# Two interleaved images in a Fourier layer: sums spread over the blocks, a root chain of 12 steps, the mixes swapped, GpSimd's long operations in two slots

**Profiler page.** One profiled execution on the slowest core, in us unless ns is written; L12 is line 12 of the kernel. 1 busy time (PEld: TensorE's weight loads), 2 busy tenths in 40 slices (PEclk: granted clock), 3 DMA queues, 4 the chain that ended last, 5 costly groups with the idle time before them and its releaser, 6 DMA issues. The chain is left out here.

```text
span 4513.4 us, 54272 instructions
## 1 busy us (share of the span) xinstructions
PE 3473.9 (77%) x18664; PEld 2086.5 (46%) x18664; DVE 2696.1 (60%) x4587; ACT 2367.0 (52%) x3944; POOL 1345.5 (30%) x853
## 2 busy tenths in 40 slices
PE   4925587878787878787778787878787879877659
PEld 1714353535353535353444444444444445434427
DVE  3826575757575757464556666656665665537848
ACT  1925464645454545454545454545454546555638
POOL 3313314141414141313223232323232322114332
PEclk9957798989898989898889998989998999999869
DMA  8831101010101010212111010101010101134498
GB/s 237 271 131 44 50 29 45 31 52 24 52 24 52 24 52 24 79 52 89 48 42 61 24 52 24 52 24 52 24 52 24 52 25 51 48 128 179 129 261 249
DMA packets 235118, 334.16 MB, mean 74 GB/s; under 512 B 38624, under 2 KB 163680, under 8 KB 228720
## 3 DMA queue, kind: packets, MB, share of 16 engines
q1 hardware_dynamic: 198112, 298.44, 19.5%
q10 hardware_dynamic: 28784, 18.44, 1.7%
q0 software_dynamic: 7968, 13.99, 1.2%
HBM read 183.99 MB, written 146.80 MB: 73 GB/s over the span
## 5 line engine op out<-in xcount | busy, mean ns | idle before, releaser
L1181 POOL TENSOR_TENSOR a_y<-a_x,a_stat 128x512 f32<-128x512 f32 x256 | 272.2, 1064 | 1731.2 <-DVEq L1351 1345.7
L1634 PE MATMUL a_result<-a_hidden,a_down 128*64 128x512 f32 x2048 | 572.0, 684 | 203.7 <-DVE a_x L1319 203.7
L1623 PE MATMUL a_wide<-a_yc,a_up_fold 64*128 64x512 f32 x2048 | 608.4, 670 | 70.1 <-ACT a_hidden L1455 68.9
L1455 ACT ACTIVATE a_hidden<-a_wide,a_up_b 128x1024 f32<-128x1024 f32 x512 | 566.8, 1107 | 150.8 <-PE a_wide L1623 150.6
L1338 DVE TENSOR_REDUCE a_stat<-a_sq 128x16 f32<-128x1024 f32 x256 | 311.3, 1216 | 362.9 <-ACT a_sq L1487 362.9
L1613 PE MATMUL a_bank<-a_dft_hi,a_y 128*128 128x128 f32 x2048 | 274.9, 299 | 212.0 <-DVE a_y L1305 212.0
L1468 ACT ACTIVATE a_delta<-a_result,a_down_b 128x512 f32<-128x512 f32 x256 | 175.6, 686 | 471.2 <-PE a_result L1634 471.2
L1442 ACT ACTIVATE a_mag<-a_o 128x512 f32<-128x512 f32 (+1 forms) x272 | 166.2, 611 | 478.5 <-DVE a_y L1305 411.1
L1278 DVE TENSOR_TENSOR a_o<-a_bank,a_mix_b 128x512 f32<-128x512 f32 (+1 forms) x272 | 180.9, 665 | 340.5 <-PE a_bank L1587 333.0
L1580 PE MATMUL a_bank<-a_xf,a_mix_fold 128*128 128x512 f32 (+1 forms) x544 | 304.6, 642 | 99.8 <-ACT a_xf L1435 99.8
L1613 PEld LDWEIGHTS a_bank<-a_dft_hi,a_y 128*128 128x128 f32 x2048 | 263.3, 212 | 250.7 <-DVE a_y L1305 215.8
(11 more groups left out here) (185 smaller groups left out, 6219.8 us busy)
## 6 DMA issues: line engine op xcount, KB each, us to landing
a_x<-rows SPq DMA_DIRECT2D x112, 512.0 KB, 4.3
rows<-a_x SPq DMA_DIRECT2D x112, 512.0 KB, 2.9
box_x<-in_x SPq DMA_DIRECT2D x64, 256.0 KB, 4.2
turned<-box_o SPq DMA_DIRECT2D x64, 256.0 KB, 3.5
a_y<-turned SPq DMA_DIRECT2D x16, 1024.0 KB, 9.5
box_x<-rows SPq DMA_DIRECT2D x16, 1024.0 KB, 24.1
turned<-box_work SPq DMA_DIRECT2D x64, 256.0 KB, 2.0
box_x<-turned SPq DMA_DIRECT2D x64, 256.0 KB, 3.8
```

The lines of the kernel that those rows point to most:

```text
L1181: G.tensor_tensor(rows(y2[:, i % 2]), x[:, row:row + HB], r[:, :, None].broadcast_to([P, HB, C]), ALU.mult).then_inc(s_y2, 1)
L1455: A(hidden[:, i % 2, j], wide[:], ACT.Gelu, bias=up_b2[:, l, j:j + 1]).then_inc(s_hid, 1)
L1623: mm = M(wide[:, half * BANK:(half + 1) * BANK], up_fold[cs, l, j * P:(j + 1) * P], yc[cs, i % 2], start=True, stop=True)
L1634: mm = M(result[half * C:(half + 1) * C, :], down[:, l, j, :], hidden[:, i % 2, j, half * BANK:(half + 1) * BANK], start=j == 0, stop=j == ...
```

**Timings so far.**

- time, median of 3: 4529.1 us (4519.93 to 4529.73)
- the profiled execution: 4515.77 us, span 4513.4 us
- TensorE matmuls busy: 3473.9 us (77%)
- VectorE busy: 2696.1 us (60%)
- ScalarE busy: 2367.0 us (52%)
- GpSimd busy: 1345.5 us (30%)
- granted TensorE clock, mean of the span: 0.903
- granted clock from 900 to 1700 us: 0.92

**Task.**

```python
def _block(x, ln1w, ln1b, ln2w, ln2b, w1, w2, b1, b2, mw1, mb1, mw2, mb2):
    residual = x
    xn = _ln(jnp.transpose(x, (0, 2, 3, 1)), ln1w, ln1b)      # layer norm over 64 channels
    xf = jnp.fft.rfft2(xn, axes=(1, 2), norm='ortho')
    xr, xi = (xf.real, xf.imag)
    o1r = relu(xr @ w1[0] - xi @ w1[1] + b1[0]);  o1i = relu(xr @ w1[1] + xi @ w1[0] + b1[1])
    o2r = o1r @ w2[0] - o1i @ w2[1] + b2[0];      o2i = o1r @ w2[1] + o1i @ w2[0] + b2[1]
    mask = (jnp.abs(o2r) > THR) | (jnp.abs(o2i) > THR)
    xs = jnp.fft.irfft2(complex(o2r * mask, o2i * mask), s=(H, W), axes=(1, 2), norm='ortho')
    x = residual + jnp.transpose(xs, (0, 3, 1, 2))
    xp2 = _ln(jnp.transpose(x, (0, 2, 3, 1)), ln2w, ln2b)
    m = gelu(xp2 @ mw1 + mb1) @ mw2 + mb2
    return x + jnp.transpose(m, (0, 3, 1, 2))
```

**Patch.** Sums: one strip a period, each right after the first slot, instead of two strips in two of four periods; one buffer for the squares instead of two. Root chain: 12 steps instead of 14 (one step of third order and one of second order, rather than three of second order), behind slot 1 of period 1 (mod 4) instead of at its end. Spectrum: TensorE does mix 2 of the chunk before ahead of mix 1; two buffers for the magnitudes, which ScalarE makes after its other work of the slot. Slots of the parts move. GpSimd: `normalise` after slot 0, `next_y` and `fold` in slots 0 and 2. Reloads come at period 3 (mod 4) instead of 0 of the next four.

```diff
-SQ = 2
+SQ = 1
-ROOT_STEPS = 14
+CUBIC = 3.0 / 8.0
+ROOT_STEPS = 12
+REST_SLOTS = (5, 7, 17, 18)
+FORWARD_SLOT, SPECTRUM_SLOT, BACKWARD_SLOT = 19, 23, 43
+NEXT_SLOTS = (47, 48, 51, 53)
 def parts_before(slot):
-    if slot <= 18:
-        return sum(slot > s for s in (2, 4, 16, 17))
-    if slot <= 22:
-        return U_FORWARD + 4 * (slot - 18)
-    if slot <= 41:
-        return U_SPECTRUM + slot - 22
-    if slot <= 45:
-        return U_BACKWARD + 4 * (slot - 41)
-    return U_NEXT + sum(slot > s for s in (45, 46, 50, 52))
+    if slot <= FORWARD_SLOT:
+        return sum(slot > s for s in REST_SLOTS)
+    if slot <= SPECTRUM_SLOT:
+        return U_FORWARD + 4 * (slot - FORWARD_SLOT)
+    if slot <= BACKWARD_SLOT:
+        return min(U_SPECTRUM + slot - SPECTRUM_SLOT, U_BACKWARD)
+    if slot <= NEXT_SLOTS[0]:
+        return U_BACKWARD + 4 * (slot - BACKWARD_SLOT)
+    return U_NEXT + sum(slot > s for s in NEXT_SLOTS)
+def strips_of(r):                      # kind 1: second layer norm, kind 2: first of the next run
+    if (r + 1) % SETS:
+        order = ((1, 0, 3), (2, 0, 2), (1, 1, 1), (2, 1, 0))
+    else:
+        order = ((2, 0, 2), (1, 0, 1), (1, 1, 1), (2, 1, 0))
+    return [(kind, u, lag) for kind, u, lag in order if (has_second(r + 1) if kind == 1 else has_first(r + 7))]
+def strips_at(n, q):
+    r = SETS * n + (q + 2) // 4
+    lag = (1 - q) % 4
+    return [(r, kind, u) for kind, u, at in strips_of(r) if at == lag] if FIRST_ROOT <= r < END_ROOT else []
...
-        mag = sb("mag", [P, 4, 2, C])
+        mag = sb("mag", [P, 2, 4, 2, C])
...
@@ sync queue
-                    if q % 4 == 0:
-                        m, k = (n, q // 4 - 2) if q >= 8 else (n - 1, q // 4 + 2)
+                    if q % 4 == 3:
+                        m, k = (n, q // 4 - 1) if q >= 4 else (n - 1, SETS - 1)
                         if 0 <= m + 1 < RUNS:
                             for u in range(2):
                                 reload(m + 1, k, u)
...
@@ GpSimd (and fold in two halves, one long operation each)
-                    if 0 <= Q + 2 < BLOCKS * RUNS:
-                        normalise(Q + 2)
                     for s in range(4):
                         parts(n, q, s, inverse, other, other, other)
-                    if q % 4 >= 2:
...
-                            next_y(m, k, q % 4 - 2)
+                        if s == 0 and 0 <= Q + 2 < BLOCKS * RUNS:
+                            normalise(Q + 2)
+                        if s in (0, 2) and comes:
+                            if q % 4 == 2:
+                                next_y(m, k, s // 2)
                             if q % 4 == 3:
-                                fold(m, k)
+                                fold(m, k, s // 2)
...
@@ VectorE
                         if j >= 2:
                             dve.wait_ge(s_masked, before + j - 1)
-                            dve.wait_ge(s_mag, before + j - 1)
...
-                    for s in range(1, 4):
+                    parts(n, q, 1, inverse, forward, spectrum, backward)
+                    for strip in strips_at(n, q):
+                        sum_up(*strip)
+                    if q % 4 == 1 and FIRST_ROOT <= r < END_ROOT:
+                        root(r)
+                    for s in range(2, 4):
                         parts(n, q, s, inverse, forward, spectrum, backward)
-                    if q % 4 == 3 and has_second(r + 1):
-                        sum_up(r, 1, 0)
...
...
@@ ScalarE (and magnitude(n, t) as a function of its own)
+                    parts(n, q, 0, other, other, magnitude, other)
+                    for strip in strips_at(n, q):
+                        square(*strip)
                     parts(n, q, 1, inverse, forward, spectrum, backward)
                     if mlp:
                         gelu(Q, 1)
+                    parts(n, q, 1, other, other, magnitude, other)
...
@@ TensorE
                     if i == 0:
                         pe.wait_ge(s_fold, SETS * (n + 1))
                         if n:
-                            pe.wait_ge(s_x, INVERSES * n)
+                            pe.wait_ge(s_x, INVERSES * n - 1)
+                    if i == 2 and n:
+                        pe.wait_ge(s_x, INVERSES * n)
...
                 def spectrum(n, t):
-                    j = t - 1
-                        M(bank[2][:, 0:cols], mix1_fold[:, l], xf[:, 0:cols], ...)
                     j = t - 2
...
+                    j = t - 1
+                        M(bank[2][:, 0:cols], mix1_fold[:, l], xf[:, 0:cols], ...)
                     if t < N_CHUNK:
```

More of the change, by code:

```diff
@@ L944, with squares_before @@
 FIRST_ROOT, END_ROOT = -7, SETS * RUNS - 1
-def squares_before(r, kind, u):
-    n = sum(2 * has_second(m + 1) + 2 * has_first(m + 7) for m in range(FIRST_ROOT, r))
-    return n + (u if kind == 1 else 2 * has_second(r + 1) + u)
+def strips_of(r):
[8 more added lines that the diff above has]
+    return [(r, kind, u) for kind, u, at in strips_of(r) if at == lag] if FIRST_ROOT <= r < END_ROOT else []
+def squares_before(r, kind=None, u=None):
+    n = sum(len(strips_of(m)) for m in range(FIRST_ROOT, r))
+    return n if kind is None else n + [(k, v) for k, v, _ in strips_of(r)].index((kind, u))
 def root_step(nc, dve, step, n, view, j):
@@ L968, in root_step @@
         ins = V.tensor_scalar(r.bitcast(I32), r.bitcast(I32), -1.0, float(RSQRT_GUESS), ALU.mult, ALU.add)
-    elif j % 3 == 2:
+    elif j in (5, 9):
         ins = V.tensor_tensor(total, r, r, ALU.mult)
-    elif j % 3 == 0:
-        ins = V.scalar_tensor_tensor(out=total, in0=total, scalar=-0.5, in1=v, op0=ALU.mult, op1=ALU.mult)
+    elif j == 6:
+        ins = V.tensor_tensor(total, total, v, ALU.mult)
+    elif j == 7:
+        ins = V.scalar_tensor_tensor(out=total, in0=total, scalar=-10.0 / 3.0, in1=total, op0=ALU.add, op1=ALU.mult)
+    elif j == 8:
+        ins = V.scalar_tensor_tensor(out=r, in0=total, scalar=5.0, in1=r, op0=ALU.add, op1=ALU.mult)
+    elif j == 10:
+        ins = V.scalar_tensor_tensor(out=total, in0=total, scalar=-0.5 * CUBIC ** 3, in1=v, op0=ALU.mult, op1=ALU.mult)
     else:
-        ins = V.scalar_tensor_tensor(out=r, in0=total, scalar=1.5, in1=r, op0=ALU.add, op1=ALU.mult)
+        ins = V.scalar_tensor_tensor(out=r, in0=total, scalar=1.5 * CUBIC, in1=r, op0=ALU.add, op1=ALU.mult)
     n[0] += 1
@@ L1148, in _ @@
                                 reload(m + 1, k, u)
+                    if q % 4 == 0:
                         m, k = (n, q // 4 - 1) if q else (n - 1, SETS - 1)
@@ L1194, in next_y, with fold @@
                                     ALU.mult).then_inc(s_y, 1)
-                def fold(n, k):
+                def fold(n, k, half):
                     number, m = SETS * (n + 2) + k, SH if k else SH - 1
-                    pool.wait_ge(s_y, 2 * number + 2)
                     yn, here = y[n % 2], slice(113 - SH * k, 113 - SH * k + m)
                     mirrored = slice(P - here.start, P - here.stop, -1)
[L1201 to L1204, removed]
+                    if half == 0:
+                        pool.wait_ge(s_y, 2 * number + 2)
+                        if k == 0:
+                            G.tensor_copy(yn[:, :, HALF:HALF + 1], upper[:, :, SH - 1:SH])
+                        G.tensor_tensor(yn[:, :, here], yn[:, :, mirrored], upper[:, :, 0:m], ALU.subtract)
+                    else:
+                        G.tensor_tensor(yn[:, :, mirrored], yn[:, :, mirrored], upper[:, :, 0:m], ALU.add
+                                        ).then_inc(s_fold, 1)
                 for n, q in periods():
                     Q = BLOCKS * n + q
-                    if 0 <= Q + 2 < BLOCKS * RUNS:
-                        normalise(Q + 2)
+                    m, k = (n, q // 4 - 1) if q >= 4 else (n - 1, SETS - 1)
+                    comes = -2 <= m and m + 2 < RUNS
                     for s in range(4):
                         parts(n, q, s, inverse, other, other, other)
-                    if q % 4 >= 2:
-                        m, k = (n, q // 4 - 1) if q >= 4 else (n - 1, SETS - 1)
-                        if -2 <= m and m + 2 < RUNS:
-                            next_y(m, k, q % 4 - 2)
+                        if s == 0 and 0 <= Q + 2 < BLOCKS * RUNS:
[3 more added lines that the diff above has]
+                                next_y(m, k, s // 2)
                             if q % 4 == 3:
-                                fold(m, k)
+                                fold(m, k, s // 2)
             @block.vector
@@ L1289, in masks @@
                 def masks(n, j):
-                    m1, before = y[n % 2], N_CHUNK * n
-                    k, kw = chunk(j), first_kw(j)
+                    before = N_CHUNK * n
+                    k, kw, lo, top = chunk(j), first_kw(j), 1 if j < 2 else 0, mag[:, j % 2, :, 0]
                     dve.wait_ge(s_mag, before + j + 1)
-                    if j:
-                        dve.wait_ge(s_masked, before + j)
```

(48 more changed lines are left out.)

**Predicted.** The prediction took TensorE, mostly waiting for others, as the layer's pace-setter. Gains of 25 us less 10 us charged left 15 us a run, over sixteen runs 240 us: 4290 us, between 4150 and 4430 us.

**After the run.** The edit saved 10.5% of the run time.

The changed kernel takes 4046.66 us (4042.18 to 4052.91), against 4524.52 us before in the same comparison: ratio 0.8946, 95% interval [0.8925, 0.8966], 478 us less. The forecast was 4290 us with a range of 4150 to 4430: the direction held, the size was half of the measured one.

What follows compares the result with a forecast made beforehand.

Steps and rivals of the forecast that it cites:

- the pile-up before the backward transform: Before the spectrum's inverse transform: VectorE's root steps and slowed mask operations delay TensorE; 4 us remains, 9 to 10 us a run saved.
- the reload: VectorE stands 84.7 us at its reload, ahead of the residual addition; the reload now comes one block earlier.
- the copy xf: Before the first mix, TensorE waits 70.9 us in about thirteen runs for ScalarE's copy.
- the wait for the residual addition: Before the second MLP product: earlier reload, later addition and unclumped sums save two thirds of 14 us, some 9 us a run.
- the swap of the mixes: In the spectrum: one product between ScalarE's copy and its reader saves 3 to 4 us of 5.4 a run.
- the clock: On TensorE, which ran matmuls at a lower clock after a wait: clock given back saves about 3 us a run.
- new stalls in the spectrum: Sums and root hold VectorE up to 5.5 us during the spectrum, and GpSimd starts inside blocks: 10 us a run charged.
- a way to end slower: Spectrum stalls TensorE one chunk each block, GpSimd stretches mask pairs 1 to 4 us: 28 us a run, 4580 us; slower 0.06.

**Why the prediction was right in direction and half in size.**

The main cause of the 478 us is the place of ScalarE's squares and of VectorE's sums and root in their queues. Before, each square stood, in ScalarE's program, behind the copy of the MLP result, which waits for a TensorE product, which waits for VectorE's residual addition; VectorE stood 362.9 us before its sums of squares. Moving only the squares ahead of that copy took 254 us off (ratio 0.9438); placing squares, sums and root as the change does, and nothing else of it, took 377 us off (0.9172); spreading the sums over the periods but leaving them at the end took 101 us (0.9777). Putting all three back into the changed kernel cost 311 us. The rest of the change adds about 98 us to the 377, from 4144.6 to 4046.66; without the new places of squares, sums and root it gives 167 us (4524.52 to 4357.78), so part of what it does is also done by them.

The step that failed is the account of where the waits come from. The forecast took the waits one by one (the pile-up before the backward transform, the reload, the copy xf) and had no term for VectorE's wait for squares behind the copy of the MLP result. Moving only the squares took off 254 us, more than the 240 us of the whole forecast.

Point by point, per run of the layer (16 runs):

- That the long wait before the backward transform would shrink to 4 us, giving 9 to 10 us: it went from 212.0 to 62.6 us in all, 9.3 us a run. Right in size. The new slots, which the forecast named beside the moved root, were not needed for it: with squares, sums and root moved alone it is 52.4 us. And with the old places of these and all the rest of the change it is 62.2 us. Either part suffices.
- That the wait for the residual addition would give 9 us: 203.7 to 71.9 us, 8.2 us a run. Right in size, half right in its reason. The forecast named the sums that no longer clump, but also the earlier reload; with the old reload times and the squares, sums and root moved it was already 76.7 us, while VectorE still waited 97.6 us for reloads (94.2 before). With the earlier reload and the old places it was 172.5 us.
- That the swap of the mixes would give 3 to 4 us: the wait for ScalarE's copy xf did vanish, from 99.8 to 0.6 us, 6.2 us a run, but the swap was not needed for most of it. With the old order in the changed kernel 12.7 us of it return and the kernel is faster by 19 us (4027.59 against 4046.66 us). With squares, sums and root moved alone, and the old order, 20.4 us were left; with their old places and the rest of the change, 0.6. So in this change the swap has no gain to its name, and the step failed; what it does alone in the kernel before was not run.
- That the clock would give 3 us: TensorE's own time in the layer fell by 78 us (2940.86 to 2863.08), 4.9 us a run. Too small by 2 us.
- That new stalls in the spectrum would cost 10 us, the term of the sum that was furthest off: the two waits that grew, for VectorE's o2 and at the start of the spectrum, did so by 77 us in all (26.8 to 70.6 and 13.8 to 47.3), 4.8 us a run. With squares, sums and root moved alone the charge was nearly right: the waits inside the spectrum other than for xf grew by 127 us net, 7.9 us a run (13.8 to 94.0 at its start, 0.9 to 55.2 for ScalarE's output of the first mix, 26.8 down to 19.3 for o2). So it is the rest of the change that brings this cost down; which part of it does was not run.
- Not in the sum at all: the waits for ScalarE's gelu (68.9 to 40.9 us), the two before the forward transform for VectorE's x and g (31.7 and 26.2, of which none is left), and before the transposes (20.9 to 13.3), together 5.8 us a run. The forecast put them at nothing and gave no reason.

The terms then measure 9.3 + 8.2 + 6.2 + 4.9 + 5.8 - 4.8 = 29.6 us a run, 474 us over 16 runs, against the 470 us by which the layer is shorter; the forecast had 25 - 10 = 15. The page of before had the missing cause in VectorE's row with 362.9 us of waiting for squares. It feeds several of TensorE's waits, not all: with the squares alone moved, the wait for the residual addition fell from 203.7 to 125.6 us, that for xf from 99.8 to 59.2 and that for the gelu from 68.9 to 37.9, but that before the backward transform only from 212.0 to 200.8.

The forecast also named a way to end slower, GpSimd stretching more of VectorE's mask operations. It was half there: their mean is 803 ns before and after (370.6 and 370.5 us in all), but 671 ns (303.4 us) with sums and root moved alone. So the places of the change as a whole give back 67 us of VectorE's busy time that the sums' new place had freed; what that costs in time was not run. Nor were the new slots, the earlier reload, GpSimd's two slots and the shorter root chain run one by one; how the 98 us divide among them stays open, except that with the swap put back alone the kernel took 19 us less.

**What to carry to other kernels.**

When an engine waits in several places at once, look for one engine that is late for more than one of them and ask what it waits for itself. Where an engine runs its instructions in order, an operation whose input is ready early should not stand behind one that waits for a chain through other engines: here moving squares of 1.05 us each ahead of copies of 0.69 us gave 254 us. And small waits belong in the sum: those that the forecast left out gave back 5.8 us a run.

**What the runs showed of the hardware.**

A pair of VectorE's masked multiplications, both inputs in SBUF, takes 1.06 us undisturbed and 6.14 us under two of GpSimd's long operations (timeline of the changed kernel):

```profile
1825.93 3.04 POOL L1222 TENSOR_TENSOR a_y<-a_stage,a_stat 128x1024 f32<-128x1024 f32 x1
1826.29 6.14 DVE L1334 SCALAR_TENSOR_TENSOR a_y<-a_mag,a_o 128x256 f32<-128x256 f32 x2
...
1828.91 3.07 POOL L1222 TENSOR_TENSOR a_upper<-a_stage,a_stat 128x1024 f32<-128x1024 f32 x1
...
1832.53 0.69 DVE L1310 TENSOR_TENSOR a_o<-a_bank,a_mix_b 128x512 f32<-128x512 f32 x1
...
1833.37 2.05 PE L1606 MATMUL a_bank<-a_mix,a_o 128*128 128x128 f32 x8 [3.59 <-DVE a_o L1310]
1833.59 1.06 DVE L1334 SCALAR_TENSOR_TENSOR a_y<-a_mag,a_o 128x256 f32<-128x256 f32 x2
```

VectorE's pair started 0.36 us after GpSimd's first operation and ended 0.45 us after its second, at 1832.43, as if each of the two had waited out one of GpSimd's; TensorE then waited 3.59 us. The Trainium skill (SBUF — State Buffer, "Who interferes with whom") states that a VectorE instruction with two SBUF inputs contends with a GpSimd instruction that reads SBUF, and calls the port pair that the two share "an exclusive lock"; the 6.14 us against 3.04 + 3.07 agree.
